# Causal attention: the transpose of the probabilities issued before the next score product

**Profiler page.** One profiled execution on the slowest core, in us unless ns is written; L12 is line 12 of the kernel. 1 busy time (PEld: TensorE's weight loads), 2 busy tenths in 40 slices (PEclk: granted clock), 3 DMA queues, 4 the chain that ended last, 5 costly groups with the idle time before them and its releaser, 6 DMA issues.

```text
span 2022.4 us, 23920 instructions; the slowest of 8 cores (2004.2 to 2022.4 us)
## 1 busy us (share of the span) xinstructions
PE 1660.5 (82%) x8544; PEld 782.6 (39%) x8544; DVE 531.1 (26%) x1044; ACT 527.7 (26%) x826; POOL 57.5 (3%) x93
## 2 busy tenths in 40 slices
PE   0779797999999888998899998777777777777774
PEld 0335453444444433443344443333333333333331
DVE  4323241324332611110011100122222232233333
ACT  0336453554433421110011110122212221212111
POOL 0000000000000000000000000000000000000000
PEclk9989896999999899999999999899999999998997
DMA  9947998443332334330023300401111111112232
GB/s 198 206 151 194 234 229 220 174 151 146 129 142 105 125 91 107 76 81 21 0 63 74 83 11 0 156 21 42 42 42 42 63 44 61 63 63 71 96 104 94
DMA packets 149616, 203.16 MB, mean 100 GB/s; under 512 B 103296, under 2 KB 109440, under 8 KB 141312
## 3 DMA queue, kind: packets, MB, share of 16 engines
q0 software_dynamic: 21904, 92.28, 17.5%
q1 hardware_dynamic: 116080, 90.48, 15.3%
q10 hardware_dynamic: 11520, 18.88, 2.6%
HBM read 165.97 MB, written 60.82 MB: 112 GB/s over the span
## 4 chain that ended last, share of the span: by engine, by line
PE 73%; ACT 10%; DMA 8%; issue 4%; another core or an unknown queue 3%; DVE 2%; ACTq 0%; SPq 0%; POOL 0%; DVEq 0%; POOLq 0%
PE psA L748 11%; PE psBC L454 10%; PE psD L647 8%; PE psA L605 8%; PE psBC L816 8%; PE psD L816 6%; PE psA L486 4%; PE psD L486 4%; PE psBC L615 4%; PE psD L615 4%; ACT pbuf L770 4%; PE psBC L514 3%; ACT pT L800 3%; DMA wst<-wu 2%
## 5 line engine op out<-in xcount | busy, mean ns | idle before, releaser
L816 PE MATMUL psBC<-vbuf,pT 128*128 128x512 bf16 x576 | 166.7, 442 | 165.5 <-ACT pT L800 163.8
L454 PE MATMUL psBC<-xns,wk_b 128*128 128x512 bf16 x1024 | 241.3, 390 | 12.5 <-ACT kst L464 11.3
L770 ACT ACTIVATE pbuf<-psA 128x512 bf16<-128x512 f32 x136 | 79.9, 593 | 555.3 <-PE psA L748 423.5
L605 PE MATMUL psA<-xnq,wgu 128*128 128x512 bf16 x768 | 177.1, 384 | 13.0 <-DMA wgu<-wuT_s 8.5
L647 PE MATMUL psD<-wdT_b,hact 128*128 128x512 bf16 x768 | 168.3, 379 | 21.3 <-ACT g_b L656 17.7
L831 DVE TENSOR_TENSOR oacc<-psBC,oacc 128x1024 f32<-128x1024 f32 x64 | 78.4, 1225 | 369.0 <-PE psBC L816 368.9
L406 DVE TENSOR_SCALAR xnr<-xkb,mvall,rstdall 128x1024 bf16<-128x1024 f32 x80 | 61.7, 810 | 392.7 <-PE psA L419 390.7
L816 PEld LDWEIGHTS psBC<-vbuf,pT 128*128 128x128 bf16 x576 | 57.1, 107 | 243.5 <-issue 205.1
L454 PEld LDWEIGHTS psBC<-xns,wk_b 128*128 128x128 bf16 x1024 | 99.6, 100 | 127.1 <-issue 24.3
L748 PE MATMUL psA<-kbuf,qT 128*128 128x512 bf16 x608 | 141.1, 386 | 8.5 <-DMA kbuf<-kT_s 8.5
L816 PE MATMUL psD<-vbuf,pT 128*128 128x512 bf16 x512 | 128.2, 395 | 0.0
(11 more groups left out here) (59 smaller groups left out, 1457.2 us busy)
## 6 DMA issues: line engine op xcount, KB each, us to landing
xkb<-xk SPq DMA_DIRECT2D x16, 2048.0 KB, 13.3
kT_s<-kst POOLq DMA_DIRECT2D x16, 1024.0 KB, 6.3
vv_s<-vst POOLq DMA_DIRECT2D x16, 1024.0 KB, 4.2
vbuf<-vv_s POOLq DMA_DIRECT2D x16, 1024.0 KB, 5.1
wgu<-wgT_s SPq DMA_DIRECT2D x48, 256.0 KB, 3.0
wgu<-wuT_s SPq DMA_DIRECT2D x48, 256.0 KB, 3.5
xkb<-xq SPq DMA_DIRECT2D x4, 2048.0 KB, 11.2
kbuf<-kT_s SPq DMA_DIRECT2D x8, 1024.0 KB, 4.8
```

The costliest lines, as they stand in the source:

```text
L454: (lambda t, dcc=dcc, pb=pb, e=e, ph=ph: t.matmul(psBC[:, ph * 512:(ph + 1) * 512], wk_b[:, dcc, e * 128:(e + 1) * 128], xns[:, pb, dcc, : ...
L605: gb=gb: t.matmul(psA[:, gb + sh * 512:gb + (sh + 1) * 512], wgu[:, par, 0, dcc, :], xnq[:, dcc, qs + sh * 512:qs + (sh + 1) * 512], start ...
L770: a.activation(out=pbuf5[:, pbr, pos, :], in_=psA[:, bk * 512:(bk + 1) * 512], func=AF.Exp, scale=1.0 / 32.0, accum_out=lsb16[:, k, s:s + 1]))
L816: tgt=tgt: t.matmul(tgt[:, eh * 512:(eh + 1) * 512], pT[:, gp, pos, kt, :], vbuf[:, ph2, kt, eh * 512:(eh + 1) * 512], start=(kt == 0), st ...
```

**Starting point.**

- time, median of 2 runs: 2018.73 us (2017.79 to 2019.67)
- the profiled execution: its time, and the span of its slowest core: 2024.11 us, 2022.4 us
- TensorE (PE) busy with matmuls, whole span: 1660.5 us (82%)
- ScalarE (ACT) busy, whole span: 527.7 us (26%)
- VectorE (DVE) busy, whole span: 531.1 us (26%)
- chain that ended last: PE 73%, ACT 10%, DMA 8%

**Reference program.**

```python
xn = layernorm(x)                       # x: (2, 8192, 1024) f32
q, k, v = xn @ Wq, xn @ Wk, xn @ Wv     # 1024 -> 1024
w = softmax(causal(q @ k.T) / sqrt(1024))
s = w @ v
g = silu(ffn(xn))                       # 1024 -> 3072 -> 1024, weights int32 / 127
out = x + s * g
```

**Change tried.** The function that held transposes, copy and AV is split in two. The transposes and the copy of sub g-1 are put into the queues before QK of sub g; AV of g-1 stays behind QK of g. No instruction is added or left out, and buffers and banks stay the same. TensorE's order becomes: transposes of g-1, QK of g, AV of g-1. ScalarE's order, which was the exponentials of g and then the copy of g-1, becomes the copy of g-1 and then the exponentials of g.

```diff
-        def emit_trav(sub):
+        pte_ms = {}
+
+        def emit_tr_pte(sub):
             s, slots, gsub = sub
             base = (gsub % 2) * 2
             pbr = gsub % 4
-            ph2 = s % 2
             n = len(slots)
...
             bank_user[base] = pte
-
+            pte_ms[gsub] = pte
+
+        def emit_av(sub):
+            s, slots, gsub = sub
+            ph2 = s % 2
+            pte = pte_ms.pop(gsub)
             E.qwait("t", "a", pte)
             E.qwait("t", "vbuf%d" % ph2, vdma_m[s])
...
             for i in range(0, len(active), 2):
+                if pending:
+                    emit_tr_pte(pending[0])
                 emit_qk(s, active[i:i + 2])
                 if len(pending) >= 2:
-                    emit_trav(pending.pop(0))
+                    emit_av(pending.pop(0))
                 if i == 0 and s >= 1:
                     issue_vbuf(s + 1)
-        while pending:
-            emit_trav(pending.pop(0))
+        sub = pending.pop(0)
+        emit_tr_pte(sub)
+        emit_av(sub)
```

**After the run.** Change in run time: -10.0%.

| | before | after |
|---|---|---|
| time, median | 2022.68 us (8 runs) | 1820.82 us (9 runs) |
| ratio, 95% interval | | 0.9004 (0.8989 to 0.9018) |
| span of the profiled execution, slowest core | 2022.4 us (core 5) | 1817.7 us (core 7) |
| PE busy | 1660.5 us (82%) | 1611.2 us (89%) |
| attention: start of the first score matmul to the start of the last matmul by V | 1283.5 to 2002.1: 718.6 us | 1280.1 to 1797.2: 517.1 us |

The kernel is 10% faster. Of either kernel some runs are disturbed, with four cores at a lower granted clock (after the change one of nine, 1970.11 us with those cores at 0.88 to 0.89; before, one of eight took 2210.32 us), and the ratios leave these out.

What follows compares the result with a forecast made beforehand. The prediction took attention to be bound by TensorE's queue, waiting for ScalarE's copy. It summed 2018.7 - 163.8 (removed wait) + 12 (waits kept) - 25 (clock) = 1842 us, range 1815 to 1872 us.

Steps and rivals of the forecast that it cites:

- Removed wait: In attention, nearly all of TensorE's 163.8 us wait for ScalarE's copy before the product by V would go.
- waits in exchange: In attention, transposes would wait for their own exponentials behind single-slot products; with first sub and drain, 12 us kept.
- The clock: In attention, matmuls by V slowed by the wait's lower clock cost 27 us, of which about 25 us would return.
- The tail behind the last matmul by V: At the kernel's end, the last finalize and its transfers would stay as they are.
- The rival: Denser attention is granted a much lower clock; matmuls mostly at half speed would give above 2100 us; slower given 0.01.

**Why the prediction was right, and which term was too small.**

**The main cause.** TensorE no longer waits, before the product by V, for ScalarE's copy of the transposed probabilities: that wait went from 163.8 us to 1.1 us, on the engine that sets the stage's length. The attention stage, from its first score matmul to its last matmul by V, fell from 718.6 to 517.1 us, which is 201.5 us, and the whole kernel from 2022.68 to 1820.82 us, 201.9 us. It takes both queues. With ScalarE's copy of the older sub put ahead of the newer exponentials alone the wait was 105.6 us and the kernel took 0.9535 of the time; with TensorE's transposes put ahead of the scores alone the wait grew to 195.6 us and the kernel took 1.0139 (1.0071 to 1.0207); with both, 0.9004. Early transposes are worth nothing while the copy stands behind exponentials that need the scores; an early copy is still exposed while its transposes come right before the product.

**The account closes.** Within the stage TensorE's idle time fell from 165.6 us (163.8 for the copy, 1.6 for VectorE, 0.2 at the transposes) to 10.3 us (1.2 before the product, 9.1 at the transposes): 155.3 us. Its busy time fell by the other 46 us: 36.4 us in the groups' own rows (the first group of eight matmuls by V in a sub, into `psBC`, 30.6 less; the second, into `psD`, 7.2 less; scores and transposes together 1.4 more), and some 10 us at the ends of groups, explained below.

**Removed wait, waits in exchange: right.** The prediction took away 163.8 us and kept an estimated 12 us, for transposes that wait for their own exponentials behind single-slot products, for the first sub and for the drain, the last sub's product. The trace after shows 10.3 us: eight waits at the transposes, of which the first sub's is 3.66 us, and one of 1.1 us before the last product. The other seven are behind single-slot products, six of about 0.65 us and one of 1.56 us. One of them, core 7:

```profile
1404.89 1.89 PE L822 MATMUL psBC<-vbuf,pT 128*128 128x512 bf16 x8
...
1406.61 0.59 ACT L770 ACTIVATE pbuf<-psA 128x512 bf16<-128x512 f32 x1
...
1407.44 0.61 PE L789 MATMUL psA<-ident_b,pbuf 128*128 128x128 bf16 x8 [0.65 <-ACT pbuf L770]
```

**The clock: mechanism right, size too small.** The prediction worked out "576 times 47 ns is 27 us that the wait costs at the lower clock" and expected 25 of it. It set the first product group's 442 ns against the second group's 395, as if the second were undisturbed; at the full clock both are 379 ns, so the second was partly slow too. (Means of durations also overstate the cost: a slow matmul lasts 634 ns, 255 more than a fast one, but the next starts 427 ns after it, as the loads of its weights show, 211 more; the 63 ns by which `psBC` was slow cost 30.6 us and not 576 times 63 ns, which is 36.3 us.) The rows of the groups give 36.4 us, and the isolated price is the same: with the wait left in place but filled with matmuls the stage was 36.0 us shorter and the granted clock went from 0.94 to 1.00. What the lower clock looked like in the kernel before (timeline of TensorE, core 5):

```profile
1397.97 1.89 PE L816 MATMUL psBC<-vbuf,pT 128*128 128x512 bf16 x8 [2.19 <-ACT pT L800]
...
1407.67 3.51 PE L816 MATMUL psBC<-vbuf,pT 128*128 128x512 bf16 x8 [2.18 <-ACT pT L800]
1410.97 2.00 PE L816 MATMUL psD<-vbuf,pT 128*128 128x512 bf16 x8
```

The same wait is followed by eight matmuls in 1.89 us one time and in 3.51 us another: the idle does not always lower the clock, but some of the time it does, to the lower of the two levels, 1.2 instead of 2.4 GHz, and the second group then starts slow as well.

**A term left out: the end of each group.** A matmul of 512 columns lasts 379 ns, but the next starts 216 ns after it when nothing stands between (eight in 1.89 us); for the transposes, which stood ahead of the wait, it is 219 and 56 ns (eight in 0.61 us). A wait therefore costs TensorE its idle time and 0.16 us more in which it still counts as busy. One sub shows it: from transposes to transposes it took 9.70 us before (1505.12 to 1514.82) and 7.35 us after, 2.35 us less, where the idle was 2.18 us. With 63 waits fewer that is 10 us, which the prediction did not count. The Trainium skill, "TensorE: Matmul & The Clock Gate", sections "Single matmul latency" and "Back-to-back issue gap", gives for the full clock (398 + N) / 2.4 ns for one matmul of N columns and, as the gap of isolated matmuls, N / 2.4 + 2.5 ns from one to the next; for 512 columns that is 379 and 216 ns, and this trace agrees with both. The second section also puts a sustained stream of weight loads and matmuls at about 131 ns each for 512 columns; in the streams of this trace it is 216 ns, and the measurement decides.

**The sum.** The prediction had -163.8 + 12 - 25, together 177 us off 2018.7 us, and so 1842 us. The stage had -155.3 - 36 - 10, together 201 us, and the kernel took 1820.82 us, inside the range of 1815 to 1872 us and near its lower end. The gain was 25 us larger than forecast: 11 us of clock, 10 us of group ends, and 3.5 us of waits. The time is only 21 us off because the median before came out 4 us above the 2018.7 us that the sum began with. The tail behind the last matmul by V was the same, 20 us, as forecast.

**The rival.** That a denser stage would be granted a much lower clock did not come about: on the slowest core of the profiled execution, at 99% busy, the granted clock was 0.99.

**What to carry to other kernels.**

When a chain crosses two engines and comes back, the order has to be looked at in both queues: the step must be early in the queue that produces it and ahead of younger work in the queue that hands it on. Moving the copy alone gained less than half here, and moving the transposes alone lost 1.4%. When a wait on TensorE is priced, add to its idle time the end of the matmul before it and the slower matmuls after it, and compare those with a group that runs at the full clock for certain.

**What the runs showed of the hardware that was not expected.**

Useless matmuls in a wait made the kernel 2% faster (0.9796, between 0.9708 and 0.9884), because TensorE kept its clock: 576 matmuls were added, the granted clock from 1301 us to the end of the stage rose from 0.94 to 1.00, and the stage lost 36.0 us.

Here waits of 1.5 us did not lower the clock as some of those of 2.2 us did. With the copy put ahead of the exponentials alone, waits of about 1.5 us remained in each sub, and behind its first microseconds six of the eight cores stayed at 1.00 to the end of the stage. The other two, 6 and 7, fell in the same stretch of time, from about 1740 to 1890 us (window of core 1, then of core 6):

```profile
1800.00:1900.00 100.00, 82.29 (x439) 39.31 (x438) 42.24 (x43) 23.91 (x54) 6.35 (x12) 1.00 0.36 116
```

```profile
1800.00:1900.00 100.00, 83.64 (x368) 36.57 (x366) 32.66 (x33) 21.53 (x50) 4.77 (x9) 0.81 0.28 98
```

This 0.81 is not the slow level that follows a wait. But for two groups behind a longer wait at 1802 us, it is the same in every group, whether a wait stands ahead of it or not: eight matmuls by V take 2.26 us, against 1.89 us at the full clock and 3.51 us in the slow group behind a wait that is shown above (core 6):

```profile
1770.02 2.26 PE L828 MATMUL psBC<-vbuf,pT 128*128 128x512 bf16 x8 [1.53 <-ACT pT L807]
1772.11 2.27 PE L828 MATMUL psD<-vbuf,pT 128*128 128x512 bf16 x8
1774.21 4.38 PE L748 MATMUL psA<-kbuf,qT 128*128 128x512 bf16 x16
```

Core 6 got through 368 matmuls in the time of 439 and set that execution's length, 1956.9 us against 1934.1 us of core 1. Its waits were nearly the same (107.3 and 105.6 us), so they do not account for the difference; what brought two cores to 0.81 was not tried and stays open.
